# The second layer norm of a recurrent block and attention kernel, made half by half: tokens 0 to 511 among the last tiles, tokens 512 to 1023 inside the first head-pair unit

## What was changed

The four token tiles of the first half get their sums of squares, `rstd`, x, statistics, `xn`, transposes and x16 inside the last two groups of channel tiles of the second half (`root_of_squares(0)`, `add_core(0)`, `ln_stats`, `ln_apply`, `turned_again(0, k)`, `x_hi_again`, `x_lo_again`), each on its engine at a given step of the tile loop. Three of the five weight splits `attn_lo` go behind them, to the last tile. After the loop TensorE waits for the gated sums alone and goes to q, k and v of sequence 0. The second half's `add_core(1)` and statistics follow on VectorE behind `k_low(0, 1)`, with `ff_lo` among them, and `ln_apply`, the transposes and x16 of the second half are at steps p = 4 and p = 6 of unit -1. The first gate product follows q, k and v and still waits for both weight splits.

```diff
+            def x_hi_again(half, k):
+
+                act.wait_ge(xT_done, 5 if half else 3 + k)
+                src = bank[2 + k] if half else bank[5]
+                act.activation(x16[0][:, k, half * HALF:(half + 1) * HALF], src[:, :], ACT.Copy, scale=X_SCALE).then_inc(xh_ready, 1)
+
+            def root_of_squares(half):
+                act.wait_ge(ss_done, half + 1)
+                act.activation(rstd[:, half * HT:(half + 1) * HT], bank[0 if half else 5][:, 0:HT], ACT.Sqrt, scale=1.0 / INTER,
+                               bias=eps_rms[:, :]).then_inc(act_step, 1)
+
+            def root_of_variance(half):
+                act.wait_ge(dve_step, 4 + half)
+                act.activation(sd[:, half * HT:(half + 1) * HT], mv[:, half * HT:(half + 1) * HT, 1], ACT.Sqrt, bias=eps_ln[:, :])\
+                    .then_inc(act_step, 1)
+
+            def scaled_biases():
+
+                act.wait_ge(attn_in, 16 * 8)
+                act.mul(q_lo[:, :], mix[:, 1:2], 0.25 * UNSCALE)
+                act.mul(bq4[:, :], bq[:, :], 0.25).then_inc(act_step, 1)
+                act.wait_ge(act_step, 9)
+                act.mul(bq_lo[:, :], bq4[:, :], mix[:, 1:2]).then_inc(act_step, 1)
+                act.wait_ge(act_step, 10)
...
@@ -810,6 +835,14 @@
                         silu_hidden(n + 1)
                     if prepare and s == 1:
                         exps(2 * half + blk + 1, 0, 4)
+                    if (half, blk) == (1, 1) and isinstance(j, int) and not last and s == 1:
+                        root_of_squares(0)
+                        scaled_biases()
+                    if (half, blk) == (1, 1) and last:
+                        if s == 0:
+                            root_of_variance(0)
+                        if s >= 2:
+                            x_hi_again(0, s - 2)
             for half in range(2):
                 for blk in range(2):
@@ -820,21 +853,7 @@
             square(2 * CT - 1, 3)
-            act.wait_ge(ss_done, 1)
-            act.activation(rstd[:, :], bank[0][:, 0:TT], ACT.Sqrt, scale=1.0 / INTER, bias=eps_rms[:, :]).then_inc(act_step, 1)
-            w_hi(0)
-
-            act.wait_ge(dve_step, 4)
-            act.activation(sd[:, :], mv[:, :, 1], ACT.Sqrt, bias=eps_ln[:, :]).then_inc(act_step, 1)
-            w_hi(1)
-            x_hi(1)
-
-            act.wait_ge(attn_in, 16 * 8)
-            act.mul(q_lo[:, :], mix[:, 1:2], 0.25 * UNSCALE)
-            act.mul(bq4[:, :], bq[:, :], 0.25).then_inc(act_step, 1)
-            act.wait_ge(act_step, 10)
-            act.mul(bq_lo[:, :], bq4[:, :], mix[:, 1:2]).then_inc(act_step, 1)
-            act.wait_ge(act_step, 11)
+            root_of_squares(1)
             def read_q(v, i):
                 act.wait_ge(qkv_done, 4 * v + i + 1)
...
@@ -893,7 +912,20 @@
                         tanh_ff(u - 1)
                     if u >= 0:
                         exp_pair(u, p)
-                    if v < BATCH:
+                    if u < 0:
+                        if p == 0:
+                            read_q(v, 0)
+                            read_q(v, 1)
+                            read_k(v, 0)
+                            read_k(v, 1)
+                            w_hi(0)
+                            root_of_variance(1)
+                            w_hi(1)
+                            tanh_gate(v, 0)
+                        if p == 6:
+                            x_hi_again(1, 0)
+                            x_hi_again(1, 1)
+                    elif v < BATCH:
                         if p == 0:
                             read_q(v, 0)
...
+
+                dve.wait_ge(xh_ready, 5 + 2 * half + k)
+                d = (slice(None), k, slice(half * HALF, (half + 1) * HALF))
+                src = bank[2 + k] if half else bank[5]
+                dve.scalar_tensor_tensor(x16[1][d], src[:, :], X_SCALE, x16[0][d], ALU.mult, ALU.subtract).then_inc(x16_ready, 1)
+
+            def add_core(half):
+
+                dve.wait_ge(act_step, 12 if half else 8)
+                r = rstd[:, half * HT:(half + 1) * HT]
+                link(dve.reciprocal(r, r))
+                dve.wait_ge(s0_ready, 2 * half + 2)
+                for t in range(half * HT, (half + 1) * HT):
+                    last = dve.scalar_tensor_tensor(x[:, t, :], gff[:, t, :], rstd[:, t:t + 1], x[:, t, :], ALU.mult, ALU.add)
+                link(last)
+
             def x_lo(n):
                 for i, (half, k) in enumerate(((0, 0), (0, 1), (1, 0), (1, 1))):
-                    dve.wait_ge(xh_ready, 4 * n + i + 1)
+                    dve.wait_ge(xh_ready, i + 1)
...
@@ -1155,34 +1205,35 @@
                         lo_part((s + 3) % 4, (s + 3) % 4, n + 3 + GROUPS)
                     if half == 1 and isinstance(j, int) and c == 0:
                         keep_sums(0)
-                    if half == 1 and isinstance(j, int) and not last and s >= 2:
+                    if half == 1 and isinstance(j, int) and j == 0 and s >= 2:
                         attn_lo(s - 2)
-                    if half == 1 and last and s < 3:
-                        attn_lo(s + 2)
-
-            for half in range(2):
-                body(half, 0, False)
-                with dve.Fori(1, NJ - 1) as j:
-                    body(half, j, False)
-                body(half, NJ - 1, True)
+                    if half == 1 and isinstance(j, int) and j == NJ // 2:
+                        if s == 2:
+                            add_core(0)
+                        if s == 3:
+                            ln_stats(range(HT))
+                    if half == 1 and last:
+                        if s == 0:
+                            dve.wait_ge(act_step, 11)
+                            ln_apply(range(HT))
+                        if s >= 2:
+                            x_lo_again(0, s - 2)
+                        if s == 3:
+                            for i in range(2, 5):
+                                attn_lo(i)
+
+            body(0, 0, False)
+            with dve.Fori(1, NJ - 1) as j:
+                body(0, j, False)
+            body(0, NJ - 1, True)
...
-            ln_apply()
-            x_lo(1)
-            ff_lo(0)
-            ff_lo(1)
-            for v in range(2):
-                link(dve.memset(v1[v][:, :, :, AD:2 * AD], 1.0))
-            link(dve.tensor_scalar(bo[:, :], bo[:, :], 0.5, None, ALU.mult))
@@ -1272,10 +1323,25 @@
                 dve.scalar_tensor_tensor(s1[:, 2 * u:2 * u + 2, :], bank[7][:, :].rearrange("p (q e) -> p q e", q=2), 0.5,
                                          bo[:, None, :].broadcast_to([P, 2, EMB]), ALU.mult, ALU.add).then_inc(s1_ready, 1)
+            q_parts(0, 0)
+            q_parts(0, 1)
+            k_low(0, 0)
+            k_low(0, 1)
+            add_core(1)
+            ff_lo(0)
+            ln_stats(range(HT, TT))
+            ff_lo(1)
+            for i in range(2):
+                link(dve.memset(v1[i][:, :, :, AD:2 * AD], 1.0))
+            link(dve.tensor_scalar(bo[:, :], bo[:, :], 0.5, None, ALU.mult))
+            values(0)
+            gated_ff(0, 0)
+            ff_up(0, 0)
+            gated_ff(0, 1)
             for u in range(-1, BATCH):
                 v = u + 1
                 ahead = v < BATCH
-                for p in range(8):
...
@@ -1324,6 +1390,9 @@
                         if ahead:
                             maxima(v, 1)
                     if p == 4:
+                        if u < 0:
+                            dve.wait_ge(act_step, 13)
+                            ln_apply(range(HT, TT))
                         if ahead:
...
@@ -1341,6 +1410,9 @@
                         maxima(v, 6)
                         maxima(v, 7)
                         ff_up(v, 3)
+                        if u < 0:
+                            x_lo_again(1, 0)
+                            x_lo_again(1, 1)
                     if p == 7 and ahead:
...
@@ -1596,6 +1668,28 @@
                     if prepare and s == 1:
                         segment(2 * half + blk + 1, 2)
                         segment(2 * half + blk + 1, 3)
+                    if (half, blk) == (1, 1) and isinstance(j, int) and not last_body and s == 0:
+                        pe.wait_ge(ssq_done, CT + 1)
+                        pe.wait_ge(exp_done, 32)
+                        squares_summed(0)
+                    if (half, blk) == (1, 1) and last_body and s in (1, 2):
+                        if s == 2:
+                            pe.wait_ge(x16_ready, 5)
+                        turned_again(0, s - 1).then_inc(xT_done, 1)
+
+            def squares_summed(half):
+                for t in range(HT):
+                    last = pe.matmul(bank[0 if half else 5][:, t:t + 1], ssq[:, half, t * P:(t + 1) * P], ones[:, 0:1],
+                                     start=True, stop=True)
+                last.then_inc(ss_done, 1)
+
+            def turned_again(half, k):
+
+                pe.wait_ge(ln_tile, TT + (half + 1) * HT)
```

(94 more changed lines are left out.)

## The program it belongs to

```python
xn = layernorm(x)
s  = ssd(xn)              # 64 heads of 64: projections, causal conv of 4 taps, chunks of 32 tokens
                          #   yg = y * silu(gate); normed = norm_w * yg * rsqrt(mean(yg*yg) + 1e-6)
                          #   return normed @ out_proj_w.T
g  = silu(experts(xn))    # top 2 of 32 experts of rank 16
x  = x + s * g
xn = layernorm(x)         # the second layer norm: the change acts here
s  = attention(xn)        # 16 heads of 16: q, k, v with biases, softmax, output projection
g  = silu(ffn(xn))        # silu(gate) * up, the 2 largest of every 4 kept, then down
return x + s * g
```

## Baseline

| What | Value |
|---|---|
| median of 3 runs | 754.33 us (753.5 to 754.64) |
| the profiled execution, its own time | 754.01 us |
| its span | 752.0 us |
| busy of the span: TensorE, VectorE, ScalarE, GpSimd | 88%, 71%, 47%, 49% |
| chain that ended last: TensorE, VectorE, ScalarE, GpSimd | 68%, 16%, 7%, 4% |
| 480 to 500 us (last tiles): TensorE, VectorE, ScalarE busy | 20.00, 13.39, 9.00 us, granted clock 1.00 |
| 500 to 510 us: the same | 9.18, 5.86, 4.31 us, clock 1.00 |
| 540 to 560 us (unit -1): the same | 13.45, 14.56, 3.02 us, clock 1.00 |
| 560 to 570 us: the same | 5.57, 3.88, 3.74 us, clock 0.62 |
| last turns of the loop, four 128x128 transposes at 498.67 us | 0.60 us |
| three conv steps of VectorE at 499.91 us | 2.30 us |

### Its profile

One profiled execution on the slowest core, in us unless ns is written; L12 is line 12 of the kernel. 1 busy time (PEld: TensorE's weight loads), 2 busy tenths in 40 slices (PEclk: granted clock), 3 DMA queues, 4 the chain that ended last, 5 costly groups with the idle time before them and its releaser, 6 DMA issues.

```text
span 752.0 us, 17551 instructions
## 1 busy us (share of the span) xinstructions
PE 664.8 (88%) x6816; PEld 425.8 (57%) x6817; DVE 535.4 (71%) x840; ACT 350.3 (47%) x601; POOL 367.8 (49%) x297
## 2 busy tenths in 40 slices
PE   2848789799999999999999999994769999999996
PEld 1313455456666566665666666663545666666654
DVE  5899658667787677775666666568674688697686
ACT  1756788464444644446444444444415243252331
POOL 4345658868787588673654765520003123133060
PEclk9888899999999999999999999995997999999998
DMA  6911100345544354412323333414000000000000
GB/s 206 353 30 33 39 16 17 82 131 126 120 113 128 78 136 117 112 44 56 72 59 83 71 76 65 83 31 169 0 1 1 2 1 1 16 1 15 1 2 28
DMA packets 112368, 51.00 MB, mean 68 GB/s; under 512 B 72976, under 2 KB 102448, under 8 KB 112304
## 3 DMA queue, kind: packets, MB, share of 16 engines
q1 hardware_dynamic: 112304, 50.09, 25.7%
HBM read 31.72 MB, written 9.44 MB: 55 GB/s over the span
## 4 chain that ended last, share of the span: by engine, by line
PE 68%; DVE 16%; ACT 7%; POOL 4%; issue 3%; DMA 1%; DVEq 0%; SPq 0%; POOLq 0%; ACTq 0%
PE bank L1385 32%; PE bank L1606 13%; PE bank L1585 5%; PE bank L1725 4%; DVE area L1069 3%; PE bank L1558 3%; PE bank L1706 3%; PE bank L1673 2%; PE bank L1689 2%; POOL area L522 2%; DVE area L1267 2%; PE bank L1714 2%; DVE area L1248 1%; POOL big L543 1%; PE bank L1373 1%
## 5 line engine op out<-in xcount | busy, mean ns | idle before, releaser
L1069 DVE SCALAR_TENSOR_TENSOR area<-bank,conv_w_sb,area 128x510 f32<-128x510 f32 (+2 forms) x256 | 190.5, 745 | 35.5 <-ACT area L692 16.2
L527 POOL TENSOR_TENSOR ssq<-ssq,area 128x512 f32<-128x512 f32 x64 | 84.4, 1318 | 119.5 <-ACT area L792 119.1
L1606 PE MATMUL bank<-big,area 128*128 128x256 f32 (+1 forms) x512 | 121.5, 380 | 0.8 <-DVE area L1129 0.8
L1115 DVE COPY area<-bank 128x512 f32<-128x512 f32 x64 | 44.2, 691 | 90.9 <-PE bank L1558 90.9
L1606 PEld LDWEIGHTS bank<-big,area 128*128 128x128 f32 x512 | 92.4, 190 | 11.4 <-DVE area L1129 1.0
L1385 PE MATMUL bank<-xh,wt 128*128 128x512 f16 x256 | 88.7, 399 | 9.2 <-DVE area L1069 8.2
L1385 PE MATMUL bank<-xh,area 128*128 128x256 f16 (+1 forms) x384 | 90.4, 310 | 2.5 <-DVE area L1217 1.1
L719 ACT ACTIVATE area<-bank,conv_b_sb,conv_w_sb 128x512 f32<-128x512 f32 x64 | 49.7, 777 | 84.4 <-PE bank L1385 84.4
L724 ACT ACTIVATE area<-area 128x512 f32<-128x512 f32 x64 | 40.3, 630 | 104.2 <-DVE area L1069 104.2
L1385 PE MATMUL bank<-xh,wring 128*128 128x512 f16 x256 | 82.0, 380 | 0.1
L628 POOL TENSOR_TENSOR late<-late 128x512 bf16<-128x512 bf16 x4 | 4.6, 1152 | 132.6 <-DVE late L1237 132.6
(11 more groups left out here) (215 smaller groups left out, 1301.4 us busy)
## 6 DMA issues: line engine op xcount, KB each, us to landing
wring<-w_in_dram SPq DMA_DIRECT2D x80, 128.0 KB, 2.5
area<-area SPq DMA_DIRECT2D x128, 64.0 KB, 2.3
wring<-kept_dram SPq DMA_DIRECT2D x32, 256.0 KB, 2.7
big<-w_out_dram SPq DMA_DIRECT2D x1, 4096.0 KB, 17.2
kept_dram<-wt SPq DMA_DIRECT2D x16, 256.0 KB, 2.1
kept_dram<-area SPq DMA_DIRECT2D x16, 256.0 KB, 2.1
x_sb<-x_dram SPq DMA_DIRECT2D x2, 512.0 KB, 4.5
big<-w_gate_dram SPq DMA_DIRECT2D x1, 1024.0 KB, 5.2
```

The costliest lines, as they stand in the source:

```text
L527: pool.tensor_tensor(ssq[:, half, :], ssq[:, half, :], sq[s % 2], ALU.add).then_inc(ssq_done, 1)
L1069: ins = dve.scalar_tensor_tensor(d[:, :, k:SEQ], s[:, :, 0:SEQ - k], w(TAPS - 1 - k), d[:, :, k:SEQ], ALU.mult, ALU.add)
L1115: dve.tensor_copy(hT[s % 2], bank[2][:, :].rearrange("p (t c) -> p t c", t=HT)).then_inc(hT_ready, 1)
L1606: last = pe.matmul(bank[6 + t // 2][:, (t % 2) * EMB:(t % 2 + 1) * EMB], yg[s % 2][:, t * P:(t + 1) * P], w, start=False, stop=False, skip ...
```

## Measured

New time over old: 1.0163, so slower.

| What | Before | After |
|---|---|---|
| median | 754.49 us (753.5 to 757.33, 4 runs) | 766.25 us (765.67 to 770.71, 4 runs) |
| ratio, 95% interval | | 1.0163 [1.0115, 1.021] |
| the profiled execution, its own time | 754.01 us | 765.67 us |
| its span | 752.0 us | 763.7 us |
| TensorE, VectorE, ScalarE busy, share of the span | 88%, 71%, 47% | 87%, 71%, 47% |

The account below looks back on a forecast made before the run. The prediction took TensorE as busy throughout the loop and VectorE as pacing unit -1's scores. It summed passage -14, loop +3, new wait +14.5 and unit -1 +2 to +5.5, so 759.8 us; forecast 760, range 755.5 to 764.5.

Parts of the forecast that it names:

- The passage goes, 14 us: Between last tile and q of sequence 0: the 16.1 us passage leaves TensorE's way but for some 2 us, gaining 14 us.
- The gate product starts about 24 us after q: Behind q and k: adds, statistics, conversion and both weight splits run first, so the first gate product starts about 24 us after q.
- Two gates and an up product take 6.6 us more, 8 to 9 at a low clock; 14.5 lost in all: From first gate product to first scores: scores stand 31 to 33 us behind q's start against 17.4, losing 14.5 us.
- The loop costs 3 us: Tile loop: added transposes and sums cost about 1.7 us, convolutions late behind ScalarE 1 to 2, 3 us in all.
- Unit -1 costs 2 us, on VectorE: Unit -1: the second half's normalisation and x splits go on VectorE, which paces the scores there, costing 2 us.

## Review

### Why the prediction was right in direction and wrong in size

The forecast was 760 us, within 755.5 to 764.5: 5.5 us lost. The changed kernel took 766.25 us, 11.8 more than the 754.49 before.

The main cause of the loss is the place of the feed-forward weight splits (the division of these weights into two f16 parts). The first gate product needs both, and the change puts them on VectorE behind q, k, the four adds to x and, for the second, the statistics: TensorE idled 9.7 us after v, and from q's start to the first scores it took 36.9 us instead of 19.1, +17.9. With nothing altered but that order (adds and statistics ahead of q's parts, the splits and ScalarE's conversions between q and k) the kernel took 752.99 us instead of 766.25, a ratio of 0.9963 [0.9932, 0.9995] to the kernel before: the whole loss, and a little more. The splits' own place and that of the adds and statistics ahead of the second one were moved together; their shares were not measured apart.

- **"The passage goes, 14 us": right.** From the last output product to q it was 16.0 us before and 2.8 after, -13.3.
- **"The gate product starts about 24 us after q": right.** It started 24.5 us after q (517.86 to 542.35).
- **"Two gates and an up product take 6.6 us more, 8 to 9 at a low clock; 14.5 lost in all": mis-sized.** From the first gate product to the scores it took 12.4 us and the loss was 17.9, 3.4 more than forecast. I closed the count one product early, before and after: a second up product stands ahead of the scores, so they stood 19.1 us behind q before the change and not 17.4. At full clock (1.5 us) it cancels in the difference. What does not cancel is the clock: it was 0.52 in that stretch, TensorE's lower level of 1.2 GHz for nearly all of it, and the two products read there took 2.76 us each and not 1.50. With TensorE kept busy through the wait by unused matmuls the same stretch took 7.9 us at a clock of 1.00, so the low clock was worth 4.5 us and not the 1.4 to 2.4 that I gave it.
- **"The loop costs 3 us": the step that failed most.** It cost 7.1. I priced VectorE's four adds to x at 1.9 us with the reciprocal, from a stretch in which GpSimd idled, and took them to fit VectorE's gaps. In the loop GpSimd works beside them: they took 4.83 us, TensorE waited 2.2 us for the copy behind them, and that tile grew by 3.4 us, 0.6 of it ScalarE's table load. That GpSimd is the reason is shown: six GpSimd adds put beside the same instructions in the kernel before stretched eight of them from 3.26 to 8.85 us. I also gave no price to the one bank that the first half's two groups of transposes share; TensorE waited 1.1 us for its reader, in a tile that grew by 1.7. With the adds moved to a tile in which GpSimd idles more, they took 2.7 us, and TensorE waited 0.4.
- **"Unit -1 costs 2 us, on VectorE": nearly.** It was 2.9, from 19.2 to 22.1 us, and VectorE was busy for 18.3 us of it instead of 15.5; the granted clock was 0.87 there and 0.98 before.
- **Missing from the sum:** 2.1 us came back behind the unit, most of it in unit 0, whose first 30 us ran at a higher clock in the profiled execution after than before (0.88 against 0.76 in their first 20 us); and 0.8 us lay ahead of the change, where executions differ by as much. 7.1 - 13.3 + 17.9 + 2.9 - 2.1 - 0.8 = 11.7, the difference of the spans.

The low clock behind the wait is not the main cause: with the wait filled by unused matmuls the kernel took 766.39 us. In its profiled execution the clock was lower in unit -1 and unit 0 instead (0.61 and 0.59 in stretches that had 0.95 and 0.92); that the filled wait moved it there is not shown.

What stays open is how much of the loop's stall reaches the end. With the adds moved alone the kernel took 770.14 us (ratio 1.0185 [1.0115, 1.0254]), and with the order mended as well 755.37 us (0.9994 [0.9966, 1.0022]), no better than with the order alone, though its loop was 3.5 us shorter in the trace, 1.7 of it because the other's profiled execution had a low clock in the loop. The clock behind the loop, which changes between executions, may be what takes the gain; no run shows it.

### What to carry to other kernels

When a serial passage is split up and moved, list for each consumer the last producer it still waits for, and where that now stands in its engine's program: work that was hidden beside the passage (here the weight splits) is bare once the passage is gone, and its order decides the result. Price an instruction by a row from the place where it will run, with the same neighbours at work. And time a saving in the whole kernel before counting it: here 4.5 us won behind one wait and 2 to 3.5 us won in the loop stood in the traces, and neither showed in the kernel's time.

### What the runs showed of the hardware

- A VectorE add with both tensor operands in SBUF (128x256 f32) took 0.41 us apiece in a row with GpSimd idle, and up to 1.55 us with GpSimd working beside it. The Trainium skill, "SBUF — State Buffer", section "SBUF: two separate sides", has VectorE and GpSimd take their shared port pair as an exclusive lock for a whole instruction, and counts VectorE instructions with two SBUF inputs in, against GpSimd instructions that read SBUF, as all of these do; the trace agrees: 1.48 us in the median where one GpSimd instruction took 1.38. The weight splits of attention, with two SBUF operands too, took 0.68 us alone and up to 1.75.
- Behind a wait of 2.2 us in the loop TensorE's granted clock averaged 0.57 and 0.61 over 4 us in two of three profiled executions with this loop, with single microseconds at 0.50, the lower level of 1.2 GHz; it stayed at 1.00 in the third. Ahead of the wait, in all three, TensorE had been busy since 400 us but for one wait of 0.64 us.
- A change of ScalarE's table to the square root and back cost 1.28 us each way in the loop, with 0.02 us between the load and its neighbours.
